# Eight-layer transformer stack: other places for the second layer's norms, turns and routing inside the first layer's attention units

## What was changed

Batches 0 and 1 are divided, added and given their statistics two steps earlier, normed and turned at the end of the same unit (b+1), and routed and ranked in the first steps of the unit behind. In unit 3 the norm of batch 2, its turn and the tile rows ("ends", "rows") stand later by up to a step. GpSimd's list is cut in other places: 6, 10+3, 13+5 and 11 scatters stand between its `rstd` computations, where it was 7, 9+4, 12+7 and 9.

```diff
 ROUTED_PLACES = {
-    1: {("stats", 0): (0, 7.1, 0)},
-    2: {("norm", 0): (0, 0.5, 0), ("front", 0): (1.2, 0, 1.5), ("R", 0): (2.5, 2.5, 3), ("rank", 0): (3.5, 0, 0),
-        ("slots", 0): (0, 3.5, 0), ("stats", 1): (0, 7.1, 0)},
-    3: {("norm", 1): (0, 0.1, 0), ("front", 1): (0.5, 0, 1), ("R", 1): (1.5, 1.5, 2), ("rank", 1): (2.5, 0, 0),
-        ("slots", 1): (0, 2.5, 0), ("stats", 2): (0, 3.2, 0), ("norm", 2): (0, 3.4, 0), ("ends", 0): (6.5, 3.6, 0),
-        ("front", 2): (5.5, 0, 5.5), ("rows", 0): (0, 5.5, 0), ("values", 0): (0, 5.6, 0), ("R", 2): (7.2, 7.2, 7), ("rank", 2): (7.6, 0, 0),
+    1: {("stats", 0): (0, 5.1, 0), ("norm", 0): (0, 6.5, 0), ("front", 0): (7.2, 0, 7.2)},
+    2: {("R", 0): (0.5, 0.6, 2), ("rank", 0): (1.5, 0, 0), ("slots", 0): (0, 1.9, 0),
+        ("stats", 1): (0, 5.1, 0), ("norm", 1): (0, 6.5, 0), ("front", 1): (7.2, 0, 7.2)},
+    3: {("R", 1): (0.5, 0.6, 2), ("rank", 1): (1.5, 0, 0), ("slots", 1): (0, 1.9, 0),
+        ("stats", 2): (0, 3.2, 0), ("norm", 2): (0, 4.1, 0), ("ends", 0): (6.5, 4.6, 0),
+        ("front", 2): (6.2, 0, 6.2), ("rows", 0): (0, 6.5, 0), ("values", 0): (0, 6.6, 0), ("R", 2): (7.2, 7.2, 7), ("rank", 2): (7.6, 0, 0),
         ("slots", 2): (0, 7.6, 0)},
 }
...
-EPILOGUE = {0: (3.5, 7, 7), (0, 3): (0.2, 3, 3), ...
+EPILOGUE = {0: (1.5, 4, 5), (0, 3): (0.2, 3, 3), ...
...
                 if (which, L, b) == ("in", 1, 1):
-                    routed_scatter(0, range(0, 7))
+                    routed_scatter(0, range(0, 6))
                 if (which, L, b) == ("in", 1, 2):
-                    routed_scatter(0, range(7, 16))
-                    routed_scatter(1, range(0, 4))
+                    routed_scatter(0, range(6, 16))
+                    routed_scatter(1, range(0, 3))
                 if (which, L, b) == ("in", 1, 3):
-                    routed_scatter(1, range(4, 16))
-                    routed_scatter(2, range(0, 7))
+                    routed_scatter(1, range(3, 16))
+                    routed_scatter(2, range(0, 5))
                 if (which, L, b) == ("in", 2, 0):
-                    routed_scatter(2, range(7, 16))
+                    routed_scatter(2, range(5, 16))
                     routed_scatter(3, range(0, 16))
```

More of the change, by code:

```diff
@@ L99 @@
 }
-EPILOGUE = {0: (3.5, 7, 7), (0, 3): (0.2, 3, 3), 2: (3.5, 5, 6), (2, 1): (0.9, 6, 6), (2, 2): (0.2, 2, 3), (2, 3): (0.5, 5, 5),
+EPILOGUE = {0: (1.5, 4, 5), (0, 3): (0.2, 3, 3), 2: (3.5, 5, 6), (2, 1): (0.9, 6, 6), (2, 2): (0.2, 2, 3), (2, 3): (0.5, 5, 5),
             6: (3.5, 7, 7), 7: (3.5, 8, 8)}
```

## The program it belongs to

```python
x = x + L0_xcond(layernorm(x), ctx_1024, ctx_1024, tau, delta, ...)   # layer 0: softmax attention, 16 heads
x = x + L0_ffn(layernorm(x), ...)                                     # layer 1, below
x = x + L1_xcond(layernorm(x), ...)                                   # layer 2
...
def L0_ffn(hidden_states, router_w, router_b, w1, b1, w2, b2):
    logits = hidden_states @ router_w + router_b
    topw, topi = jax.lax.top_k(softmax(logits), 4)
    topw = topw / sum(topw)
    combine = sum(one_hot(topi, 16) * topw[..., None])
    # out = sum over experts e of (gelu(x @ w1[e] + b1[e]) @ w2[e] + b2[e]) * combine[:, e]
```

## Where the time went without the edit

| | before |
|---|---|
| median of 3 runs | 958.8 us (952.59 to 963.71) |
| profiled execution | 957.21 us, span 955.2 us |
| PE busy | 703.7 us (74%) |
| DVE busy | 574.0 us (60%) |
| ACT busy | 348.8 us (37%) |
| POOL busy | 253.4 us (27%) |
| granted TensorE clock, whole span | 0.86 |

### One profiled run, no edit

One profiled execution on the slowest core, in us unless ns is written; L12 is line 12 of the kernel. 1 busy time (PEld: TensorE's weight loads), 2 busy tenths in 40 slices (PEclk: granted clock), 3 DMA queues, 4 the chain that ended last, 5 costly groups with the idle time before them and its releaser, 6 DMA issues.

```text
span 955.2 us, 13153 instructions
## 1 busy us (share of the span) xinstructions
PE 703.7 (74%) x3874; PEld 458.0 (48%) x3874; DVE 574.0 (60%) x1924; ACT 348.8 (37%) x629; POOL 253.4 (27%) x304
## 2 busy tenths in 40 slices
PE   2777762748947776657865775867888778789998
PEld 1223331738937651223455654466665433346665
DVE  6656655315603453577564457797768766878754
ACT  6255421424514323434532332202323455443322
POOL 2240366460071517152234332132011110000000
PEclk9999875778967876888878887887989999999999
DMA  6274021334433334032513210002343111034440
GB/s 163 57 223 149 20 78 65 93 113 119 136 97 108 83 104 109 3 80 80 194 56 92 59 42 0 1 1 75 133 125 138 49 50 50 20 75 97 100 101 12
DMA packets 76527, 80.08 MB, mean 84 GB/s; under 512 B 9420, under 2 KB 63365, under 8 KB 75178
## 3 DMA queue, kind: packets, MB, share of 16 engines
q1 hardware_dynamic: 58922, 62.59, 23.1%
q0 software_dynamic: 5120, 10.50, 3.8%
q10 hardware_dynamic: 12416, 6.16, 2.3%
HBM read 49.99 MB, written 23.12 MB: 77 GB/s over the span
## 4 chain that ended last, share of the span: by engine, by line
PE 46%; DVE 24%; issue 14%; ACT 6%; another core or an unknown queue 3%; POOL 2%; SPq 2%; ACTq 1%; DMA 1%; DVEq 0%; POOLq 0%
PE psum_all L956 5%; PE psum_all L972 5%; DVE s_nmx L1393 4%; PE psum_all L747 3%; PE psum_all L723 3%; PE psum_all L725 3%; PE psum_all L862 2%; PE psum_all L849 2%; PE psum_all L851 2%; PE psum_all L704 2%; ACT s_hT L2191 2%; PE psum_all L663 2%; DVE s_stats L1277 2%; PE psum_all L797 2%
## 5 line engine op out<-in xcount | busy, mean ns | idle before, releaser
L2191 ACT ACTIVATE s_hT<-psum_all 77x1024 f32<-77x1024 f32 x96 | 95.9, 1019 | 57.3 <-PE psum_all L725 39.7
L1393 DVE TENSOR_REDUCE s_nmx<-psum_all 128x4 f32<-128x308 f32 x192 | 83.4, 473 | 49.2 <-PE psum_all L704 47.1
L2638 POOL TENSOR_SCALAR s_vare<-s_mv 128x4 f32<-128x4 f32 x40 | 11.6, 290 | 378.8 <-DVE s_mv L1280 369.9
L723 PE MATMUL psum_all<-s_t,s_ks 128*77 128x512 bf16 x192 | 82.7, 431 | 11.2 <-ACT s_hT L2191 5.0
L972 PE MATMUL psum_all<-s_arena,s_hT 128*128 x376 | 63.0, 303 | 29.3 <-issue 29.0
L704 PE MATMUL psum_all<-s_ks,s_t 128*128 128x308 bf16 x192 | 56.9, 341 | 33.9 <-DVE s_nmx L1393 18.3
L725 PE MATMUL psum_all<-s_t,s_ks 128*77 128x512 bf16 x192 | 81.6, 425 | 0.0
L747 PE MATMUL psum_all<-s_hT,s_v 77*32 77x512 f32 x384 | 57.3, 670 | 31.1 <-ACT s_hT L2191 29.1
L2548 POOL DMA_INDIRECT s_w<-routed_y,s_cT x64 | 61.6, 963 | 69.5 <-issue 69.5
L2534 POOL DMA_INDIRECT routed_x<-s_x_normed,s_cT x64 | 62.5, 976 | 50.5 <-DVE s_cT L1613 32.2
L972 PEld LDWEIGHTS psum_all<-s_arena,s_hT 128*128 128x128 f32 x376 | 54.9, 204 | 34.0 <-issue 33.0
(11 more groups left out here) (309 smaller groups left out, 1476.0 us busy)
## 6 DMA issues: line engine op xcount, KB each, us to landing
s_t<-q_parts SPq DMA_DIRECT2D x66, 128.0 KB, 3.0
routed_y<-s_hT ACTq DMA_DIRECT2D x22, 256.0 KB
s_ks<-s_att SPq DMA_DIRECT2D x72, 77.0 KB, 2.1
q_parts<-s_qparts SPq DMA_DIRECT2D x11, 384.0 KB
s_arena<-in_w SPq DMA_DIRECT2D x2, 2048.0 KB, 12.0
s_arena<-choices SPq DMA_DIRECT2D x4, 1024.0 KB, 5.6
s_arena<-gates SPq DMA_DIRECT2D x8, 512.0 KB, 8.2
s_w<-gates SPq DMA_DIRECT2D x8, 512.0 KB, 8.8
```

Source lines behind the costliest of these rows:

```text
L723: pe.matmul(PS[0:SK, k + y, :], KS1[:, h, keys], T1[:, u % QS, h // HPG, :], start=True, stop=False)
L1393: read(job, dve.tensor_reduce(nmx[:, u % 2, i, HPG * g:HPG * g + HPG], PS[:, k, 0:HPG * SK].rearrange("p (h s) -> p h s", h=HPG), AX.X, AL ...
L2191: read(("S", L, b, p), nc.scalar.activation(Eexp[:, (PAIRS * u + p) % ES, :, :], PS[0:SK, k:k + 2, :], ACT.Exp))
```

## Measured

New time over old: 1.0048, so close to no change.

The changed kernel takes 964.83 us (median of 40 runs, 953.84 to 973.76) against 958.61 us for the kernel before (40 runs, 951.91 to 964.25). The ratio is 1.0048, interval 1.0031 to 1.0065: slower by about half a per cent, 4.6 us by the ratio. The medians lie 6.2 us apart, since the ratio leaves out those runs of the changed kernel that were over 1.5% above its fastest. The profiled execution took 962.86 us with a span of 960.8 us.

The account below looks back on a forecast made before the run. It took GpSimd's list of scatters, not TensorE, as the bound: 7.3 us gained less 1.3 for a thirteenth scatter moves the gate 6.0 us, so 958.8 - 6.0 = 952.8 us, 8 times in 10 between 945 and 960.

Parts of the forecast that it names:

- One part of its picture: Start of layer 1: its first load waits for the last scatter of batch 1; TensorE sits idle 7.79 us for it.
- the division among the maxima: Units 1 and 2, step 1: VectorE's division among the score maxima may cost up to 1 us, within the uncertainty.
- 10 us earlier: Slots for batch 0 made some 10 us before 108.39, for batch 1 some 10 us before 133.71.
- the 3.64 us of before: GpSimd between batches 0 and 1: no longer starved for 3.64 us, as slots come earlier.
- 7.3 us: Unit 3: statistics of batch 2 reached earlier by 3.8 us and about 3.5 us, 7.3 us together.
- a missing stall of 3.77 us: Head of unit 3: TensorE no longer waits 3.77 us for the norm of batch 1; counted as 3.8 us.
- a freer GpSimd: Unit 3: freer GpSimd and routing bring the statistics of batch 2 about 3.5 us earlier.
- The thirteenth scatter: GpSimd after the rstd of batch 2: 13 scatters instead of 12 follow it, costing 1.3 us.
- its strongest rival: Units 1 and 2 grow 2 to 3 us each, thirteenth scatter adds 1.3: about 962 us; over 1% slower had 0.07.

Follow-up runs that it names:

- the second trace: The changed kernel itself run and traced once more, nothing edited; 964.62 us, ratio 1.0021 to the kernel before on this chip.

## Looking back

### Why the prediction was wrong

The prediction was 952.8 us, 6.0 us faster; the kernel became slower by 0.48% (interval 0.31 to 0.65%), 964.83 against 958.61 us by the medians. One part of its picture held: the first loads of layer 1 are issued when the last scatter of batch 1 has landed, and TensorE waits for them (7.79 us before, 7.96 us after), so the start of layer 1 follows GpSimd. What failed are the terms that lead there. The largest was put at no more than 1 us and measured about 4 to 7.

**The main cause: the division now stands ahead of the score maxima.** The prediction let units 1 and 2 keep their lengths, with up to 1 us for the division among the maxima. In unit 1 the old division stood on VectorE behind all maxima of the next unit, where TensorE did not wait for it. Moved to step 1 it adds its 2.7 us to a chain: maximum, score product, turn of batch 3, query projection, split, maximum. TensorE stalls 1.91 us for the first such maximum. In all six traces with the early division the query projection behind it took 1.83 to 2.08 us, in both without it 1.12 us. In that part of the unit, between its first and second value product (products of softmax weights and values), the granted clock was 0.77 to 0.93 in the six and 1.00 in the two, so TensorE ran partly at 1.2 GHz and not at 2.4, after the stall. The Trainium skill ("TensorE: Matmul & The Clock Gate", Part 1) says the same in general: "the default state is throttled, and activity releases the throttle". The traces agree: the clock was 1.00 in the busy unit 1 before, and 0.50 while TensorE mostly stood idle ahead of layer 1 (144 to 168 us).

That part of unit 1 took 7.72 us in both traces without the early division and 10.5 to 11.3 us in all six with it. The whole unit grew from 22.72 us to 26.6 to 29.7 us in five executions of the same code. With the division alone moved in the kernel before it took 26.83 us; with the division put back late in the changed kernel it took 23.69. That is the cause of unit 1's growth from both sides. The time of the kernel doesn't show it as clearly. The division alone moved cost 1.2 us (interval from 1.7 us faster to 4.1 slower), and putting it back left 964.16 us, as slow as the changed kernel on that chip (964.62); TensorE then waited 3.77 and 4.03 us for the norms of batches 0 and 1 instead. So the link from unit 1 to the kernel's time goes by the sum of the stages below and not by a run.

**Unit 2 grew for a related reason.** Routing, slots and division now follow one another on VectorE in steps 0 and 1, ahead of the maxima. Up to its second value product unit 2 took 17.07 us in three executions of the changed code, and 14.70 before. With the division alone moved it took 13.67 us, with the routing of batch 0 put back 14.76, with the slots read ahead of the division 16.88. So neither the early division nor its company with a late routing brings the growth of 2.4 us; it appears where routing and division both stand early. What early routing costs with a late division can't be read apart from TensorE's wait of 3.77 us for the norm there. The whole unit took 27.38, 27.45 and 25.71 us in those three executions, against 24.95 before.

**The slots did not come 10 us earlier.** Counted from the end of unit 1 the first scatter of batch 0 came after 15.85 us in place of 22.34, which is 6.5 us earlier; the first of batch 1 came 5.5 us earlier in its unit. As the units had grown, both stand later in the trace: at 109.58 against 108.39 us and at 138.33 against 133.71. GpSimd still waited 3.90 us for the slots of batch 1, where the prediction had counted the 3.64 us of before as won.

**Unit 3 gained half of what was counted.** The prediction credited the statistics of batch 2 with 7.3 us, from a missing stall of 3.77 us and a freer GpSimd. Counted from the end of unit 2, the rstd of batch 2 (the factor its norm needs) came after 24.23 us in place of 27.83: 3.6 us gained. TensorE's stall at the head fell from 3.77 to 0.91 us, but a new one of 4.28 us came three steps on. It needs GpSimd's scatters: with the second ten scatters of batch 0 held back it vanished in the one trace taken, and the projection of batch 2 came 4.6 us earlier in the unit.

**The thirteenth scatter did cost 1.3 us, but the path behind it got 2.7 us shorter.** From the rstd of batch 2 to the last scatter of batch 1 it took 16.88 us against 15.57, as predicted. The prediction stopped there. From that scatter to the first turn of layer 1 it took 11.74 and 11.78 us in two traces of the changed kernel, and 14.46 before. The loads of the first tiles are issued on SyncE's queue while GpSimd still scatters batch 2. These are loads in the chain of waits before: start, duration, queue and line.

```profile
157.92 0.71 SPq L2728
...
162.15 0.70 SPq L2728
...
168.02 0.34 SPq L2728
...
168.55 0.33 SPq L2728
```

The first loads stand 4.2 us apart in the trace before, and 3.5 and 2.8 us apart in the trace after, while GpSimd scatters; soon after it stopped they follow every 0.52 us.

The change leaves five scatters of batch 2 in this stretch, where there were seven. GpSimd's last scatter there ended at 164.27 us before and at 169.74 us after, and the first turn of layer 1 came 4.59 and 4.22 us behind it. In seven of eight traces it came 4.0 to 4.6 us behind the end of the stretch. In the eighth (routing of batch 0 put back), where more scatters followed almost at once, it came 5.7 us behind it, and the loads stayed 1.4 to 3.5 us apart. So all scatters of the stretch count for the start of layer 1, 18 in place of 19: from the rstd to the first turn it took 28.62 us against 30.03. This is read from the traces; no run changed the number of scatters alone.

The sum of the second trace, where the head of unit 1 had its usual clock: +5.3 in unit 1, +2.5 in unit 2, -3.7 up to the rstd of batch 2, +1.4 up to the last scatter of batch 1, and -2.7 from there to the first turn of layer 1 give 2.8 us later. The first trace has 4.4 us, with 2.5 us of low clock at the head of unit 1. The ratio of 40 runs says 4.6 us. On the chip of the second trace the ratio was 1.0021, or 2.0 us, but its interval (0.9990 to 1.0052) holds 4.6 us too, so the runs do not tell the two apart.

The prediction named this side as its strongest rival: units 1 and 2 growing by 2 to 3 us each, the statistics of batch 2 no earlier, 962 us. That was the mechanism, with unit 1's part too small. The 962 us are close by luck: with the statistics no earlier and one scatter more its own terms give 960.1 us. The rival got no chance of its own, and the range ended at 960 us.

### What to carry to other kernels

Before moving work earlier on an engine that has idle time, read what stands behind the new place in its order. Here the division had slack behind the last maximum and none ahead of the maxima: 2.7 us of VectorE put into a chain of short handshakes cost TensorE over 4 us in that unit, because the stall also lowered its clock. A gain taken from removing one stall should be checked against the next producer on the path, here GpSimd, before it is counted in full. And a sum should run to the first instruction that waits: ending it at the last scatter missed 2.7 us.

### What the runs showed of the hardware that was not expected

In unit 3 VectorE waits for TensorE's ranks of batch 1, and ScalarE for scores where batch 1 is routed at the unit's head. These waits ended only 1.6 to 2.0 us after the last scatter of GpSimd's running stretch, in seven traces: at 131.70 us for a stretch ending at 130.07 (before), at 136.32 for 134.44 (changed). The profile names the releaser as "remote". With no stretch running (the second ten scatters of batch 0 held back, one trace) the wait was 0.48 us in place of 4.54. So the long wait did not occur without the scatters; how they hold up a wait on TensorE is not shown. A stretch alone isn't enough either: the ranks of batch 2 were read 0.35 us after VectorE's last operation with scatters under way.

SyncE's queue was slow beside the scatters too. In the kernel before, the first two loads of layer 1 took 0.70 us each to issue, and the first three stood 4.2 us apart (157.92, 162.15 and 166.34 us), while GpSimd scattered. The last scatter of the stretch ended at 164.27 us; from 168.02 us on an issue took 0.33 us and the loads came 0.52 us apart. Where scatters went on (routing of batch 0 put back) the first five loads stood 1.4 to 3.5 us apart, up to 179.80 us. What the queue and the scatters share is not shown.
